# Weight preparation on GpSimd placed under the attention, in an explicit order of all steps

## The edit

The keyed ranges are replaced by a written list, in which all steps of all engines have new places. `w2_mix` becomes six steps, and the gate of `W2` is multiplied in before the rounds and no longer after the transform (both act on different axes). The raw weights of the first feed-forward part get a buffer of their own (`raw`) in place of a ring of four, whose memory later holds the low halves. `w2a` and `w2b` move to where the query, key and value weights were and are loaded once rotary work is done with that memory; `woutp` and the projection are loaded once the heads are transposed. The list is shown in the two parts that hold most of the moved GpSimd steps.

```diff
+PLAN = """
...
+mod_mm 0 1 1; rotate 3; rowmax 0 0 1; max_mm 0 0 2; scale_out 1; split 0 0; heads_out 0 6; qk_high 2; heads_out 0 7;
+qk_high 3; mod_mm 1 1 1; rope 3; mod_out 0 1 1; max_mm 0 1 0; rms_scale 3; gates_T 0; qk_low 2; mod_out 1 1 1;
+gates_out 0; qk_low 3; gates_T 1; heads_T 1 4; rowmax 0 0 2; gates_out 1; heads_T 1 0; heads_out 1 4; max_T 0 0;
+max_mm 0 1 1; neg_out 0 0; rowmax 0 1 0; heads_T 1 5; heads_T 1 1; rowmax 0 1 1; max_mm 0 1 2; heads_T 1 2;
+rowmax 0 1 2; score_mm 0 0 0; max_mm 1 1 0; max_T 0 1; rowmax 1 1 0; score_mm 0 0 1; causal 0 0 0; neg_out 0 1;
...
+max_mm 1 1 7; silu 1 0 0; gu_mm 1 0 2; silu 1 0 1; w2_mix 1 0; rowmax 1 1 6; silu 1 0 2; gu_mm 1 0 3; hidden 1 0 1;
+rowmax 1 1 7; silu 1 0 3; causal 1 0 5; w2_mix 1 1; hidden 1 0 2; max_T 1 1; neg_out 1 1; score_mm 1 0 6;
+gu_mm 1 0 4; hidden 1 0 3; absolute 0 0; silu 1 0 4; gu_mm 1 0 5; sparsify 0 0 0; sparsify 0 0 1; score_mm 1 1 0;
+exp 1 0 6; gu_mm 1 0 6; exp 1 1 0; causal 1 0 6; pv_out 1 0; score_mm 1 1 1; exp 1 1 1; pv_mm 1 0 4; w2_mix 2 0;
+score_mm 1 1 2; pv_mm 1 0 5; exp 1 1 2; pv_mm 1 0 6; score_mm 1 1 3; exp 1 1 3; score_mm 1 1 4; hidden 1 0 4;
+pv_mm 1 1 0; sparsify 0 0 2; exp 1 1 4; pv_mm 1 1 1; score_mm 1 1 5; sparsify 0 0 3; exp 1 1 5; score_mm 1 1 6;
+causal 1 1 4; pv_mm 1 1 2; pv_mm 1 1 3; exp 1 1 6; causal 1 1 5; pv_mm 1 1 4; silu 1 0 5; pv_mm 1 1 5; causal 1 1 6;
+out_T 1 0; scale_out 2; pv_mm 1 1 6; silu 1 0 6; gu_mm 1 0 7; hidden 1 0 5; normalise 1 0; silu 1 0 7; pv_out 1 1;
+hidden 1 0 6; out_T 1 1; absolute 0 1; w2_mix 2 1; hidden 1 0 7; down_mm 1 0 0; normalise 1 1; sparsify 0 1 0;
+sparsify 0 1 1; att_T 1; att_out 1; ln_out 1 1; sparsify 0 1 2; down_mm 0 1 0; sparsify 0 1 3; residual 0 1;
...
+"""
...
+    words = [step.split() for step in PLAN.split(";") if step.strip()]
+    return [(w[0],) + tuple(int(n) for n in w[1:]) for w in words]
...
-        (259.1, 507.5, [("split", 0, i) for i in range(4)]),
-        (454, 590.4, [("w2_mix",)]),
-        (2229.2, 2452.2, [("scale_out", 2)]),
-        (690.9, 1907, [("scale_out", 3)]),
...
-        stage = at("stage", [P, 4, 2 * 2 * DC * P])
+        low_area = cursor[0]
+        raw = at("raw", [P, FC, 2, DC, P])
...
+        (gua_lo,), _ = over(low_area, ("gua_lo", [P, FC, 2, DC, P], R32))
...
-        (gub, w2a, w2b), end = over(area, ("gub", [P, FC, 2, DC, P]), ("w2a", [P, FC, D]), ("w2b", [P, FC, D]))
+        (gub,), end = over(area, ("gub", [P, FC, 2, DC, P]))
...
-        (gua_hi, gua_lo, pj_hi, pj_lo, pg), e2 = over(
+        (gua_hi, w2a, w2b, pj_hi, pj_lo, pg, woutp_s), e2 = over(
+            ("pj_lo", [P, KC, DC, P], R32), ("pg", [P, KC, DC, P]), ("woutp_s", [P, KC, D]))
+        (pj_raw,), _ = over(e2 - 3 * 4 * KC * D, ("pj_raw", [P, KC, DC, P]))
...
-            for n in range(4):
-                stage_load(n)
+            for i in range(FC // 2):
+                load(f"wgu0{i}", raw[:, 2 * i:2 * i + 2], wgu0[:, 2 * i:2 * i + 2])
...
-            for b in range(HALVES):
-                for g in range(GROUPS):
-                    shift(b, g)
-            stage_load(4)
+            sp.wait_ge(*done("rotate", TILES - 1))
+            sp.wait_ge(*done("rms_cos", TILES - 1))
+            load("w2", w2a[:], w2t)
+            for g in range(GROUPS):
+                shift(0, g)
+            sp.wait_ge(*all_of("heads_T", LAST))
+            load("woutp", woutp_s[:], woutp)
+            load("wproj", pj_raw[:], wproj)
+            for g in range(GROUPS):
+                shift(LAST, g)
             load("wgate", pg[:], wgate)
             sp.wait_ge(*all_of("score_mm", LAST))
             load("wgu1", gub[:], wgu1)
-            load("w2", w2a[:], w2t)
-            sp.wait_ge(*all_of("pv_mm", LAST))
-            load("woutp", woutp_s[:], woutp)
...
+                whole, hi, lo = split_parts(w, i)
+                g.tensor_tensor(lo, whole, hi.bitcast(F32), ALU.subtract).then_inc(split_low, 1)
...
-            def w2_mix():
-
-                pool.wait_ge(came["w2"], 16)
-                src, dst = w2a, w2b
-                for r in range(3):
-                    s = 1 << r
-                    a = src[:].rearrange("p (m two s) d -> p m two (s d)", two=2, s=s)
-                    z = dst[:].rearrange("p (m two s) d -> p m two (s d)", two=2, s=s)
-                    g.tensor_tensor(z[:, :, 0], a[:, :, 0], a[:, :, 1], ALU.add)
-                    last = g.tensor_tensor(z[:, :, 1], a[:, :, 0], a[:, :, 1], ALU.subtract)
-                    if r < 2:
-                        link(last)
-                    src, dst = dst, src
-                last.then_inc(sig["w2_mix"], 1)
+            def w2_mix(r, part):
+
+                if r == 0 and part == 0:
+                    pool.wait_ge(*done("scale_out", 3))
+                    pool.wait_ge(*done("qk_low", TILES - 1))
+                if r and part == 0:
+                    pool.wait_ge(*done("w2_mix", r - 1, 1))
+                src, dst = (w2b, w2a) if r % 2 else (w2a, w2b)
+                s = 1 << r
+                a = src[:].rearrange("p (m two s) d -> p m two (s d)", two=2, s=s)
+                z = dst[:].rearrange("p (m two s) d -> p m two (s d)", two=2, s=s)
+                g.tensor_tensor(z[:, :, part], a[:, :, 0], a[:, :, 1], (ALU.add, ALU.subtract)[part]).then_inc(sig["w2_mix"], 1)
 
             def scale_out(n):
 
                 pool.wait_ge(*done("gates_out", n // 2))
-                if n == 3:
-                    pool.wait_ge(*done("had_out", FC // 2 - 1))
-                else:
-                    pool.wait_ge(came[("wout", "wdn", "woutp")[n]], 16)
+                pool.wait_ge(came[("wout", "wdn", "woutp", "w2")[n]], 16)
                 w = (wout_s, wdn_s, woutp_s, w2a)[n]
...
-                act.wait_ge(came[f"stage{n % 4}"], 16 * (n // 4 + 1))
-                if i == 0:
-                    act.wait_ge(*all_of("heads_T", LAST))
-                a.copy(split_parts(w, i)[0], stage[:, n % 4]).then_inc(split_high, 1)
+                act.wait_ge(came["wproj" if w else f"wgu0{i}"], 16)
+                if w == 0 and i == 0:
+                    act.wait_ge(*done("qkv_mm", TILES - 1))
+                whole, hi, _ = split_parts(w, i)
+                a.copy(hi, whole).then_inc(split_high, 1)
...
-                pe.wait_ge(*done("scale_out", n))
+                pe.wait_ge(*(done("scale_out", n) if n < 3 else done("had_out", FC // 2 - 1)))
...
-                pe.wait_ge(*done("w2_mix"))
+                pe.wait_ge(*done("w2_mix", 2, 1))
```

More of the change, by code:

```diff
@@ L195, in modulation @@
     return [("mod_mm", l, half, part), ("mod_out", l, half, part)]
-def steps():
[L200 to L230, removed]
-        (259.1, 507.5, [("split", 0, i) for i in range(4)]),
[L232 to L253, removed]
-        (454, 590.4, [("w2_mix",)]),
-        (2229.2, 2452.2, [("scale_out", 2)]),
-        (626.3, 832.7, [x for i in range(FC // 2) for x in (("had_mm", i), ("had_out", i))]),
-        (690.9, 1907, [("scale_out", 3)]),
[L258 to L269, removed]
@@ new lines @@
+PLAN = """
+silu_c; mod_mm 0 0 0; ln_stats 0 0; wq_high; ln_T 0 0; pad_rows 0; mod_out 0 0 0; pad_rows 1; ln_out 0 0; wq_low;
+qkv_out 0; ln_lo 0 0; qkv_mm 0; ln_stats 0 1; qkv_mm 1; tables; mod_mm 1 1 0; rms_cos 0; rotate 0; qkv_out 1;
+ln_out 0 1; rotate 1; ln_T 0 1; mod_out 1 1 0; rms_cos 1; mod_mm 0 1 0; rms_root 0; mod_mm 1 0 1; mod_mm 0 0 1;
+qkv_mm 2; ln_lo 0 1; rope 0; rope 1; rotate 2; rms_scale 0; rms_scale 1; qk_high 0; qkv_mm 3; mod_out 1 0 1;
+qk_high 1; mod_out 0 0 1; mod_out 0 1 0; qk_low 0; qkv_out 2; qk_low 1; heads_T 0 0; rms_cos 2; qkv_out 3;
@@ new lines @@
+heads_T 0 1; heads_T 0 2; heads_out 0 0; rms_cos 3; heads_T 0 4; heads_T 0 5; heads_T 0 6; rms_root 1; neg_a;
+heads_T 0 3; heads_out 0 1; heads_out 0 2; mod_mm 1 0 0; heads_out 0 4; heads_out 0 5; heads_out 0 3; rope 2;
+max_mm 0 0 0; mod_out 1 0 0; heads_T 0 7; rms_scale 2; max_mm 0 0 1; rowmax 0 0 0; pad_rows 2; pad_rows 3;
+mod_mm 0 1 1; rotate 3; rowmax 0 0 1; max_mm 0 0 2; scale_out 1; split 0 0; heads_out 0 6; qk_high 2; heads_out 0 7;
+qk_high 3; mod_mm 1 1 1; rope 3; mod_out 0 1 1; max_mm 0 1 0; rms_scale 3; gates_T 0; qk_low 2; mod_out 1 1 1;
@@ new lines @@
+gates_out 0; qk_low 3; gates_T 1; heads_T 1 4; rowmax 0 0 2; gates_out 1; heads_T 1 0; heads_out 1 4; max_T 0 0;
+max_mm 0 1 1; neg_out 0 0; rowmax 0 1 0; heads_T 1 5; heads_T 1 1; rowmax 0 1 1; max_mm 0 1 2; heads_T 1 2;
+rowmax 0 1 2; score_mm 0 0 0; max_mm 1 1 0; max_T 0 1; rowmax 1 1 0; score_mm 0 0 1; causal 0 0 0; neg_out 0 1;
+max_mm 1 0 0; scale_out 3; rowmax 1 0 0; score_mm 0 0 2; pv_mm 0 0 0; max_mm 1 0 1; heads_T 1 3; rowmax 1 0 1;
+max_mm 1 0 2; rowmax 1 0 2; score_mm 0 1 0; heads_T 1 6; max_mm 1 0 3; rowmax 1 0 3; score_mm 0 1 1; causal 0 0 1;
@@ new lines @@
+causal 0 0 2; max_mm 1 0 4; rowmax 1 0 4; score_mm 0 1 2; causal 0 1 0; pv_mm 0 0 1; pv_mm 0 0 2; causal 0 1 1;
+max_mm 1 0 5; pv_out 0 0; causal 0 1 2; split 0 1; heads_out 1 0; heads_out 1 5; exp 0 0 0; heads_out 1 1; exp 0 0 1;
```

(64 more changed lines are left out.)

## The program it belongs to

```python
for l in (0, 1):
    sa, ca, ga, sb, cb, gb = silu(c[l]) @ wmod[l]          # ga, gb kept away from zero
    h = layernorm(x) * (1 + ca) + sa
    x = x + ga * mixer_l(h)      # 0: causal attention, 16 heads of 16, rmsnorm and rotary; 1: conv, scan, gate
    h = layernorm(x) * (1 + cb) + sb
    x = x + gb * feed_l(h)
feed_0 = lambda h: sparsify_2to4(silu(h @ w_gate) * (h @ w_up)) @ w_down   # keeps the two largest of four
feed_1 = lambda h: fwht(silu(h @ W1.T) * (h @ W3.T)) @ W2.T                # Walsh-Hadamard over 1024 channels
```

## The kernel as it stood

| what | value |
|---|---|
| measured time, median of 3 (lowest, highest) | 243.58 us (242.9, 243.76) |
| profiled execution, span of the slowest core | 244.4 us (all cores 239.7 to 244.4) |
| TensorE, VectorE, ScalarE, GpSimd busy | 170.5, 167.1, 102.5, 70.9 us |
| TensorE busy in 60 to 90, 90 to 120, 120 to 150 us | 26.45, 29.44, 11.00 us |
| VectorE busy in the same stretches | 21.04, 16.16, 27.81 us |
| GpSimd busy in the same stretches | 8.93, 16.82, 16.22 us |
| mean granted clock there | 1.00, 0.89, 0.72 |
| `w2_mix`, six GpSimd operations | from 118.94, 2.34 to 2.79 us each |
| first `sparsify` (L1017 to L1034), first to last operation | starts 115.00, last one starts 137.25 |
| second `sparsify`, the same eleven operations and shapes | starts 139.45, last one starts 144.44 and takes 0.42 us |
| `L868` of the norms elsewhere (at 146.96 and 153.87) | 0.17 us each |

### Profiler output for the unedited kernel

How to read it: one execution, slowest core, us unless ns; L and a number is a source line. 1 busy time by engine, 2 the same in 40 slices (tenths; PEclk the granted TensorE clock), 3 DMA queues, 4 the chain that set the end, 5 groups by cost and what they waited for, 6 DMA issues and landing times. The chain is left out here.

```text
span 244.4 us, 3369 instructions; the slowest of 8 cores (239.7 to 244.4 us)
## 1 busy us (share of the span) xinstructions
PE 170.5 (70%) x1166; PEld 137.4 (56%) x1166; DVE 167.1 (68%) x409; ACT 102.5 (42%) x198; POOL 70.9 (29%) x61
## 2 busy tenths in 40 slices
PE   0359839999799799999500497996665068273795
PEld 0348729786465357579500385996554058261694
DVE  3276999896766857416999897687927848877121
ACT  2043455605655653986000302356633098740310
POOL 4001453100134051478899300004656400000000
PEclk9999995758999996799965599999979558679589
DMA  4999920000000005049300000000000000000000
GB/s 82 261 265 304 344 89 0 0 0 5 1 1 3 4 1 172 3 164 310 131 0 0 0 0 0 3 1 4 0 0 0 0 0 3 0 0 1 0 3 21
DMA packets 5681, 13.30 MB, mean 54 GB/s; under 512 B 1152, under 2 KB 3104, under 8 KB 5280
## 3 DMA queue, kind: packets, MB, share of 16 engines
q1 hardware_dynamic: 5664, 13.08, 17.0%
HBM read 12.91 MB, written 0.13 MB: 53 GB/s over the span
## 5 line engine op out<-in xcount | busy, mean ns | idle before, releaser
L957 DVE TENSOR_REDUCE mx<-bank 128x1 f32<-128x384 f32 (+3 forms) x44 | 25.6, 634 | 8.3 <-PE bank L1198 8.3
L745 ACT ACTIVATE PT<-bank 128x512 f32<-128x512 f32 x40 | 21.6, 595 | 15.7 <-PE bank L1220 15.6
L1287 PE MATMUL bank<-wdn_s,H 128*128 128x256 f32 x32 | 9.3, 454 | 18.3 <-issue 18.3
L1134 PE MATMUL bank<-silu_c,wmod 128*128 128x1 f32 x96 | 14.1, 274 | 10.3 <-DMA wmod<-in_wmod 10.3
L757 ACT ACTIVATE sg<-bank 128x256 f32<-128x256 f32 x20 | 7.4, 388 | 32.5 <-DVE H L1005 18.0
L1134 PEld LDWEIGHTS bank<-silu_c,wmod 128*128 128x128 f32 x96 | 14.1, 229 | 10.6 <-DMA wmod<-in_wmod 10.3
L594 POOL TENSOR_SCALAR_AFFINE_SELECT PT<-PT 128x512 f32<-128x512 f32 (+1 forms) x12 | 9.4, 787 | 35.3 <-ACT PT L745 35.3
L1122 PE MATMUL bank<-h_hi,gua_hi 128*128 128x256 f32 x64 | 18.7, 292 | 0.7 <-issue 0.7
L1287 PEld LDWEIGHTS bank<-wdn_s,H 128*128 128x128 f32 x32 | 7.3, 234 | 20.0 <-issue 18.8
L1123 PE MATMUL bank<-h_lo,gua_hi 128*128 128x256 f32 x64 | 17.8, 278 | 0.0
L1124 PE MATMUL bank<-h_hi,gua_lo 128*128 128x256 f32 x64 | 17.8, 278 | 0.0
(11 more groups left out here) (174 smaller groups left out, 474.8 us busy)
## 6 DMA issues: line engine op xcount, KB each, us to landing
wmod<-in_wmod SPq DMA_DIRECT2D x4, 512.0 KB, 11.1
stage<-in_wgu SPq DMA_DIRECT2D x4, 512.0 KB, 10.6
gub<-in_wgu SPq DMA_DIRECT2D x1, 2048.0 KB, 9.9
wmod<-in_wmod SPq DMA_DIRECT2D x4, 256.0 KB, 11.6
wdn_s<-in_wdn SPq DMA_DIRECT2D x1, 1024.0 KB, 11.2
w2a<-in_w2t SPq DMA_DIRECT2D x1, 1024.0 KB, 13.2
wq_raw<-in_wqkv SPq DMA_DIRECT2D x1, 768.0 KB, 9.6
X<-in_x SPq DMA_DIRECT2D x2, 256.0 KB, 5.8
```

The source lines that it names most:

```text
L745: last = a.activation(PT[:, slot, s], ps("st", b, g, u, s)[:], ACT.Exp)
L957: last = v.tensor_reduce(mx[:, group(b, g), t, 2 * i + s:2 * (i + n) - 1 + s:2], ps("mx", b, g, u, s)[:, 0:n * w].rearrange("p (j k) -> p ...
L1134: last = mm(ps("mod_mm", l, half, part)[:, j:j + 1], wmod_s[l][:, c, o:o + P], silu_c[:, l, c:c + 1], start=c == 0, stop=c == DC - 1)
L1287: last = mm(ps("y", n, b)[:, D * t:D * t + D], act_t[:, P * t:P * t + P], w, start=j == 0 and t == 0, stop=j == len(srcs) - 1 and t == til ...
```

## Expected

The prediction took the kernel, where the change acts, to be bound by VectorE, and VectorE by GpSimd. From 243.6 us it took 23.1 (17.3 + 5.8) and 2, and added 4 given back: about 222 us, range 214 to 231.

## Timing with the edit

The kernel now needs 8.9% less time.

The changed kernel takes 223.56 us (median of 5, 221.35 to 226.09), the kernel before, run beside it, 243.58 us (median of 5); the ratio is 0.9106 with a 95% interval of 0.9065 to 0.9147, a gain of 20.0 us by the medians. The ratios in this document are taken from executions in the faster of the chip's two states alone, while the medians take all, so a quotient of medians can lie up to one per cent higher (here 0.918). The forecast was 222 us.

The account below looks back on a forecast made before the run.

Parts of the forecast that it names:

- 17.3 us for the first sparsify: First sparsify block, 115.00 to 137.66 us: some 17.3 us are VectorE waiting for GpSimd's long operations, to be removed.
- 5.8 us for the late products: Late in the kernel, VectorE operations held by two gate products, on the chain that ends last: about 5.8 us removed.
- 4 us given back in the attention: Attention: VectorE work on SBUF held at times, masks queued behind products, TensorE nearly full; about 4 us given back.
- 2 us from the first sparsify running before the attention has ended: First sparsify, running before the attention has ended: a further 2 us may be gained.
- its two large terms: VectorE's waits for GpSimd removed: 17.3 us in the first sparsify block and 5.8 us late in the kernel.
- The strongest way to a slower kernel: Attention: all 27 us of GpSimd work holds VectorE or masks, giving about 247 us; chance of slower 0.03.

## Looking back

### Why the prediction was right, and which step missed

**The main cause, and its size.** GpSimd's six butterfly rounds of W2 stood beside VectorE's first sparsify. VectorE was held for about the length of a round at each of six operations, and TensorE waited for VectorE. With the rounds alone left out, the kernel before took 232.8 in place of 244.2 us, and TensorE's idle time ahead of the down matmuls fell from 18.33 to 6.49 us. With the rounds alone put back beside the second sparsify, the changed kernel took 235.3 in place of 223.6 us. The same work is worth 11.4 us removed and 11.8 us put back; this is more than half of the 20.0 us gained. The Trainium skill, in "SBUF — State Buffer", section "Who interferes with whom", says that a VectorE instruction with two SBUF inputs contends with a GpSimd instruction that reads SBUF, and that the ports they share are an exclusive lock, so that issue order decides which of the two waits. The traces agree: a bf16 operation of 0.29 us took 2.31 us beside rounds, while row maxima (one input, from PSUM) and the products with one input in PSUM kept their 0.63 and 0.42 us.

**17.3 us for the first sparsify.** The hold was sized rightly, but it was not all due to the rounds: its first operation, of 3.41 us, lay beside the product of the down weights, and a split moved up when the rounds were out. Over the cores, the stretch from the first attention residual to the first feed-forward residual took 58.2 us on average. It fell to 45.4 us with the rounds left out, and to 43.3 us with GpSimd's preparation moved and the other engines in the order of the kernel before, 14.9 us less. In the changed kernel it takes 48.3 us; but there steps of all engines moved across its ends, so this does not measure the term by itself.

**5.8 us for the late products.** Right as a cost: with these two products left out, the stretch from the end of layer 0 to the end fell from 57.7 to 51.6 us on average. But in the changed kernel the same stretch still takes 54.2 us in core 0 and up to 55.2 in others. So 2.6 to 3.6 us of this term were given back in the tail. The new order puts transform matmuls there, with 1.11 us of them on the chain that ends last, and what makes up the rest was not isolated.

**4 us given back in the attention: the step that missed.** The prediction took it that the moved work would hold VectorE and the masks for some microseconds. With the rounds left out, the changed kernel took 223.1 us against 223.6 us: nothing that can be measured was given back by them. The gate products were not left out there, so their share is not measured; in the profiled core VectorE did only row maxima and one scaling of them beside the two products of 4.5 us, none of them held, and one pair of masks stood right behind the second. What the prediction did not see is that this depends on where VectorE's small operations lie. With the preparation moved under the attention and the other engines in the order of the kernel before (the old order), the kernel took 240.3 us. In its slowest core two operations on 128x2 elements took 2.15 and 2.64 us beside GpSimd's; TensorE, which takes its steps in order, waited 0.31 and 0.55 us behind the first and 2.94 us behind the second, and its granted clock, down at 0.50 from 50 us on as in the kernel before, stayed there to 80 us. The first attention residual came at 101 to 105 in place of 89 to 91 us. With these operations kept nearly clear of GpSimd's, still in the old order, the kernel took 233.5 us. The step that failed is therefore the term for what the attention gives back: for the rounds it is about 0 us in the new order, and in the old one the first residual came 12 us later on average (102.2 in place of 90.2 us). That the short waits kept the clock down is borne out by eight cores of one execution, but was not tested by itself.

**2 us from the first sparsify running before the attention has ended.** It does so now (108 to 118 us), but no run isolated what this is worth.

**What was left out of the sum: the order of the other engines.** The sum counts only what moving GpSimd's work takes away and gives back. The kernel that does this alone, with the gates kept nearly clear, took 233.5 us, 11 us above the forecast; it still had the down product, a second product and a split beside its first sparsify. The changed kernel is 9.9 us faster than that one. The first residual comes at 77.6 to 86.2 us, in the old order with clear gates at 89.4 to 95.2, and the stretch to the end of layer 0 takes 28.3 to 28.5 us where that kernel takes 34.7 to 35.0. A part of this is again VectorE and GpSimd kept apart: the last sparsify of layer 0 took 8.3 us beside the sums of the convolution before and takes 5.9 us after (170.58 to 178.92 and 153.10 to 159.04 in the chain). How much of the rest is order and how much is clock was not separated. That the forecast of 222 us was so near the 223.56 measured is in good part luck. The mechanism and its two large terms were right, and alone they carried the kernel to about 233 us; gains of the order, which the sum did not count, made up the rest.

The strongest way to a slower kernel, all 27 us of GpSimd work holding VectorE or the masks, did not come about. The two kernels in the old order, both still faster than the kernel before, show that part of it is real: they differ only in where GpSimd's steps lie, and one takes 240.3 us, the other 233.5.

### What to carry to other kernels

Do not only look for idle time of GpSimd when you place its work; look for a stretch in which VectorE reads PSUM. Row maxima beside a round kept their duration, while an operation on 128x2 elements in SBUF took 2.64 us beside GpSimd's in place of 0.16 and TensorE waited 2.94 us. Put such small operations on the path of TensorE into a gap of GpSimd's, since a wait of 1.4 us went with more than 5 us at half the clock.

### What the runs showed of the hardware that had not been expected

- When GpSimd issues long operations without a gap, VectorE gets one instruction with its inputs in SBUF through for each: five in a row took 2.31 to 2.84 us, whatever their own 0.29 to 0.69 us.
- A wait of 1.44 us in TensorE's queue marked whether a core went on at 1.2 or 2.4 GHz: in one execution, four cores with a wait of 1.39 to 1.48 us had a granted clock of 0.50 in 65 to 70 us, and four without it 1.00. At the first residual the two groups were 3.2 us apart on average. The Trainium skill, in "TensorE: Matmul & The Clock Gate", section "What's actually happening", describes a gate that sets the array's clock by how busy it was of late; the fall behind the wait agrees with it. Less plain is how long the lower level lasts: in the slowest core of the kernel that took 240.3 us it was granted to 80 us, although TensorE was busy for 4.84 to 5.00 us of each 5 us from 60 to 75 us, and no run here shows why.
- The faster kernel spreads its cores more: 212.0 to 219.6 us against 239.7 to 244.4. In the changed kernel core 0 had a granted clock of 0.54 and 0.50 in 45 to 50 and 50 to 55 us and core 3 had 0.80 and 0.86; from 65 to 75 us core 0 was at 0.50 once more and core 3 at 1.00. They reached the first residual at 86.2 and 77.8 us.
